# A perceiver on one core: the third layer's attention and bank as two streams over all eight tiles

**Profile.** How to read it: one execution, slowest core, us unless ns; L and a number is a source line. 1 busy time by engine, 2 the same in 40 slices (tenths; PEclk the granted TensorE clock), 3 DMA queues, 4 the chain that set the end, 5 groups by cost and what they waited for, 6 DMA issues and landing times. The chain is left out here.

```text
span 2440.3 us, 25078 instructions
## 1 busy us (share of the span) xinstructions
PE 1795.4 (74%) x9382; PEld 1340.3 (55%) x9382; DVE 890.7 (36%) x3085; ACT 636.7 (26%) x1435; POOL 143.6 (6%) x150
## 2 busy tenths in 40 slices
PE   4979797982898299238797979846999377763994
PEld 3757566672676155126575757545888255542773
DVE  5454535235000455864343433330110344452111
ACT  1424242330221135142324242322222022220210
POOL 0000000003000314000000000001000200002002
PEclk9989898785899599557888898977999655555997
DMA  4010101005342310001000000014554200002442
GB/s 189 1 43 1 43 1 43 1 1 229 126 143 83 87 29 1 0 0 39 1 20 1 20 1 1 1 39 166 181 181 160 61 17 18 18 9 87 139 138 84
DMA packets 58891, 146.61 MB, mean 60 GB/s; under 512 B 16182, under 2 KB 40787, under 8 KB 50195
## 3 DMA queue, kind: packets, MB, share of 16 engines
q1 hardware_dynamic: 54162, 132.43, 16.0%
q0 software_dynamic: 4608, 12.59, 1.6%
HBM read 124.09 MB, written 20.89 MB: 59 GB/s over the span
## 5 line engine op out<-in xcount | busy, mean ns | idle before, releaser
L344 PE MATMUL PS<-work 128*128 128x256 f32 (+7 forms) x3904 | 683.1, 332 | 24.3 <-PEq L269 10.9
L344 PEld LDWEIGHTS PS<-work 128*128 128x128 f32 (+2 forms) x3904 | 555.7, 180 | 163.9 <-issue 48.1
L344 PE MATMUL PS<-params,work 128*128 128x256 f32 (+2 forms) x1056 | 265.5, 405 | 20.3 <-DVE X L1421 19.6
L344 PEld LDWEIGHTS PS<-params,work 128*128 128x128 f32 x1056 | 189.4, 202 | 94.7 <-issue 71.5
L1179 ACT ACTIVATE work<-PS,work 128x256 f32<-128x256 f32 (+2 forms) x248 | 121.6, 490 | 375.6 <-PE PS L344 375.6
L432 DVE TENSOR_TENSOR work<-PS,work 128x512 f32<-128x512 f32 x128 | 88.4, 690 | 236.5 <-PE PS L391 236.3
L391 PE MATMUL PS<-work 64*128 64x256 f32 (+1 forms) x512 | 158.3, 444 | 2.2 <-DVE work L578 2.2
L344 PE MATMUL PS<-work,params 128*128 128x128 f32 (+4 forms) x480 | 136.7, 452 | 26.7 <-DMA work<-ctxT 21.0
L950 POOL DMA_INDIRECT slots_in<-XN_all,work x48 | 50.3, 1048 | 1528.7 <-DVE work L1071 1515.0
L464 ACT ACTIVATE work<-work,maxes 128x256 f32<-128x256 f32 x256 | 118.6, 504 | 57.4 <-DVE maxes L440 57.4
L1197 DVE TENSOR_TENSOR work<-PS,work 128x256 f32<-128x256 f32 (+2 forms) x78 | 33.0, 423 | 255.0 <-PE PS L344 255.0
(11 more groups left out here) (333 smaller groups left out, 1962.1 us busy)
## 6 DMA issues: line engine op xcount, KB each, us to landing
work<-l2f_experts SPq DMA_DIRECT2D x28, 1024.0 KB, 5.3
work<-l0f_experts SPq DMA_DIRECT2D x14, 1024.0 KB, 5.3
work<-l3f_experts SPq DMA_DIRECT2D x14, 1024.0 KB, 5.2
slots_out<-work SPq DMA_DIRECT2D x68, 128.0 KB
work<-ctxT SPq DMA_DIRECT2D x16, 512.0 KB
work<-slots_in SPq DMA_DIRECT2D x62, 128.0 KB, 2.1
params<-params_a SPq DMA_DIRECT2D x1, 5696.0 KB, 22.0
params<-params_e SPq DMA_DIRECT2D x1, 4354.0 KB, 30.2
```

The costliest lines, as they stand in the source:

```text
L344: last = nc.tensor.matmul(out_, lhsT(i), rhs(i), start=(first and i == 0), stop=(last_ and i == n - 1))
```

**Old kernel.**

- median of 3 runs: 2442.19 us (2428.31 to 2457.57)
- profiled execution: 2442.78 us
- its span: 2440.3 us
- busy in the span: TensorE: 1795.4 us (74%)
- VectorE: 890.7 us (36%)
- ScalarE: 636.7 us (26%)
- GpSimd: 143.6 us (6%)

**Computes.**

```python
def _L2_xattn_ref(query, key, value, mask, Wq, bq, Wk, bk, Wv, bv, Wo, bo):
    q = _proj_heads(query, Wq, bq)      # 16 heads of width 16
    k = _proj_heads(key, Wk, bk)
    v = _proj_heads(value, Wv, bv)
    scores = jnp.einsum('bhqd,bhkd->bhqk', q, k) / jnp.sqrt(jnp.asarray(DK, q.dtype))
    scores = jnp.where(mask[:, None, None, :], jnp.asarray(-1000000000.0, scores.dtype), scores)
    p_attn = jax.nn.softmax(scores, axis=-1)
    ctx = jnp.einsum('bhqk,bhkd->bhqd', p_attn, v)
    ctx = ctx.transpose(0, 2, 1, 3).reshape(query.shape[0], -1, NH * DK)
    return ctx @ Wo.T + bo

def _L2_attn_ref(q, k, v):              # a bank of 2048 keys and values
    scores = jnp.einsum('btd,nd->btn', q, k)
    sqrt_n = jnp.sqrt(jnp.asarray(scores.shape[-1], scores.dtype))
    norm = jnp.linalg.norm(scores, axis=-1, keepdims=True)
    gated = jax.nn.gelu(scores / norm * sqrt_n, approximate=False)
    return jnp.einsum('btn,no->bto', gated, v)

x = x + _L2_xattn_ref(_layernorm(x, axis=-1), ctx_1024, ctx_1024, mask_BxS2_bf0, ...)
x = x + _L2_attn_ref(_layernorm(x, axis=-1), L2_attn_k, L2_attn_v)
```

**Modification.** The lane programs of the third layer and the block ahead of them go; one block with programs for all five engines takes their place. Attention now runs as one stream through all eight tiles, then the bank as a second one.

- The eight masks are loaded by one transfer, ahead of the context; context, keys, values, masks and spread queries have two buffers each. GpSimd fills the ones, makes the masks and spreads the queries.
- x is normalised, transposed and multiplied for the queries by groups of four tiles ahead of the first unit.
- A unit is one head pair with both batches: 64 units. TensorE's order per unit is: transposes of u, scores of u+2, mixes of u-1, and then, by the place r of the unit in its tile, keys of the next tile (r = 0, 1), transposes of the last tile's result (2), its projection (4), values of the next tile (5, 6).
- After the last unit, x is normalised again by groups and the bank runs tile by tile: gated transposes of t, scores of t+1, mix of t. Squares and gelu go by quarters of 512 columns, the copies of the transposed quarters by turns to ScalarE and VectorE.
- The helper class `Free` moves out of `b2_tensor` unchanged.

The diff, cut to its core:

```diff
-    for L in LANES:
-        L.XN, L.XNT = work(D), work(DC, P)
...
+    QUERIES_APART = [work(32, SEQ), work(32, SEQ)]
+    CTXT, KT2 = ([work(DC, 512), work(DC, 512)] for _ in range(2))
+    GATED, GATED_T = (REGION[:, n * 2048:(n + 1) * 2048] for n in range(2))
...
+    def e2_load(sp):
+        sp.dma_start(RAW_B, dram["mask_b"].rearrange("(t p) k -> p t k", p=P)).then_inc(S("mask"), 16)
+        for t in range(TILES):
+            if t >= 2:
+                sp.wait_ge(S("l2x v"), 2 * (t - 1))
+            sp.dma_start(CTXT[t % 2].rearrange("p c t -> p (c t)"), stacked("ctxT", t)).then_inc(S(f"ctxT {t % 2}"), 16)
...
+    def e2_pool(pool):
...
+                for b in range(2):
+                    at = 8 * (2 * blk + b)
+                    nc.gpsimd.tensor_tensor(
+                        QUERIES_APART[t % 2][:, at:at + 8, :],
+                        QT2[:, blk, t * P + SEQ * b:t * P + SEQ * (b + 1)].unsqueeze(1).broadcast_to([P, 8, SEQ]),
+                        K["headmask"].unsqueeze(2).broadcast_to([P, 8, SEQ]), ALU.mult).then_inc(S("l2x queries"), 1)
...
+    def e2_vector(dve):
...
+        for u in range(UNITS_E + PAIRS):
+            t, r = u // PAIRS, u % PAIRS
+            if u < UNITS_E:
+                maximum(u)
+            if r == 1 and t:
+                divide(t - 1)
+                if t == TILES:
+                    norm(0, "l2a")
+            if r == 6 and t:
+                add(t - 1, "l2x", SIDE[1][:, 0:D], E["l2x_bo"])
+            if r == 7 and t + 1 < TILES:
+                keep_values(t + 1, 0)
+            if r == 0 and 0 < t < TILES:
+                keep_values(t, 1)
+        norm(1, "l2a")
...
+    def e2_scalar(act):
...
+        for u in range(UNITS_E + 4):
+            t, r = u // PAIRS, u % PAIRS
+            if 1 <= u <= UNITS_E:
+                keep_turned(u - 1)
+            if u < UNITS_E:
+                exps(u)
+            if r in (1, 2) and t + 1 < TILES:
+                keep_keys(t + 1, r - 1)
+            if r == 3 and t:
+                keep_o(t - 1)
...
+    def e2_tensor(pe):
...
+        for i in range(DC):
+            keys(0, i)
+        for b in range(2):
+            values(0, b)
+        for g in range(GROUPS):
+            turn_normed(g, "l2x", SIDE)
+            queries(g)
+        scores(0)
+        scores(1)
+        for u in range(UNITS_E + 5):
+            t, r = u // PAIRS, u % PAIRS
+            if u < UNITS_E:
+                turn(u)
+            if u + 2 < UNITS_E:
+                scores(u + 2)
+            if 1 <= u <= UNITS_E:
+                mix(u - 1)
+            if t + 1 < TILES and r in (0, 1):
+                keys(t + 1, r)
+            if t and r == 2:
+                turn_o(t - 1)
+            if t and r == 4:
+                project(t - 1)
+            if t + 1 < TILES and r in (5, 6):
+                values(t + 1, r - 5)
...
+        turn_normed(0, "l2a", MIXES)
+        pe.wait_ge(S("l2a xnT"), DC)
+        bank_scores(0)
+        turn_normed(1, "l2a", MIXES)
...
+        for t in range(TILES):
+            turn_gated(t)
+            if t + 1 < TILES:
+                bank_scores(t + 1)
+            bank_mix(t)
...
-        @block.vector
-        def _(dve):
-            for L in LANES:
-                nc.vector.memset(L.V, 1.0)
...
-    lanes_block(e_load, e_vector, e_scalar, e_tensor)
```

**Outcome.** The kernel now needs 6.5% less time.

The changed kernel takes 2306.46 us (median of four runs, 2278.15 to 2328.37) where the kernel before takes 2447.15 beside it (four runs): ratio 0.935, 95% interval 0.923 to 0.947. The ratio is not that of the two medians: two of the four runs of the changed kernel, the profiled one (2328.37) among them, fell in a slower state of the chip and are left out of it. In a second set of runs the ratio was 0.941 (0.934 to 0.949). I had said 2344, and 2318 to 2385: the direction was right, the gain was larger than the range.

What follows compares the result with a forecast made beforehand. TensorE was taken as the bound, idle or low-clocked for part of the third layer. Its terms 31 + 234 + 25 + 128, less 2, gave 416 us against 514.7, 99 less: 2344 us for the kernel, range 2318 to 2385.

Steps and rivals of the forecast that it cites:

- The diff adds and removes practically no product: Third layer: units are cut differently but hold the same products, only the order changes; at most some 145 us to gain.
- Attention, 234 us forecast: Third layer's attention: 64 units of 2.57 (164.5), keys and values 50, o and projection 9.6, handing over 9.6 us.
- hand-overs: Attention: six more steps per tile at about 0.2 us each, 9.6 us in all.
- The ring over ScalarE: Attention: ScalarE's copy and exponentials between two sets of transposes take 2.1 us, under the unit's 2.57, so hidden.
- The 0.24 wait: TensorE's wait in a 5.37 us full-clock round of the kernel before, used to size attention's handing over per step.
- Start, 31 us forecast: From the layer's border to attention: load, first keys and values, normalised X, transposes, queries, first scores and chain; 31 us.
- Crossing, 25 us forecast: Between attention's last mix and the bank's first gated transposes: 25 us, of which 12 idle, once instead of four times.
- Bank, 128 us forecast: Bank stream: first tile 18, six of 16.7, last without scores 9.5 us; squares to gelu hidden under the mix.
- The low clock (1): Attention stays at 1.2 GHz after the start's wait: +195 us at worst, 2539 us; chance 4%.
- The look-ahead (2): Attention: look-ahead fails and each unit takes the whole chain, 4.2 us; +104, 2448 us, no change; chance 4%.
- Nothing of the bank was exposed (3): Bank's norm and gelu outlast the mix (+20), or VectorE's extra steps delay units (+16): 2360 to 2385 us; chance 17%.
- More is won: First load lands at once and handing over costs nothing: 2318 to 2325 us; chance 7%.

Runs made afterwards that it cites:

- the run in one half: Changed kernel with mixes in runs of two products, both batches written to partitions 0 to 63 from the third tile on; layer 387.6 us.
- the lanes with the new cut: Kernel before with its two lanes and order kept, but units of one head pair with both batches; layer 473.8 us, whole-kernel ratio 0.984.
- without the keys: Changed kernel with the second tile's keys made at places r = 3, 4 of the first tile instead of 0, 1; layer 370.0 us.

**Where the prediction was right and where it was wrong.**

- **Wrong: "The diff adds and removes practically no product ... but still hold two products of 256 columns, four transposes and eight small mixes".** The count was right, the price was not: I carried the mixes' 1.11 us from the earlier trace rows into a unit that writes to both halves. What the runs showed in its place is a mix of 0.58 us instead of 1.04, since its products into different halves overlap: 64 x (1.04 - 0.58) = 29 us of TensorE's time at full clock, about 23 of the layer by the run in one half, and 41 in the lanes, where part of it ran at the low clock. A row of the kernel before had it, in the stream of the layer before, where sixteen instructions of double width go to both halves in 0.61 us. I took from that stream only its clock and its look-ahead:

```profile
941.79 0.61 PE L1459 MATMUL PS<-work 128*64 128x34 f32 x16
```

- **Attention, 234 us forecast, 192 measured** (1155.40 to 1347.4). Mixes 29 as above; scores and transposes 1.54 in my unit, 1.39 measured, 9.6 (the lanes with the new cut still have 1.54, so this goes with the stream); hand-overs 9.6 forecast, about 2.6 measured (16 units without side work, 0.16 longer). Against that stand 1 us more for keys and values (7.30 a tile instead of 7.14), 1.7 for the low clock in the first unit and 2 for two waits on exponentials in the last tile (1.15 and 0.90). The scores of the first two units I had counted twice, in the start and here, 2 us: 234 - 29 - 9.6 - 7 + 1 + 1.7 + 2 - 2 = 191, and 1 us stays open. The ring over ScalarE, 2.1 us in the forecast and "cover, not bound", had the right size: units without side work are 2.07 to 2.22 us apart, and there it is the bound, since TensorE's own unit fell under it. The 0.24 wait that I carried over belongs to the lanes, and it stands there in the lanes with the new cut as well.
- **Start, 31 us forecast, 31.3 measured.** Right as a sum. The first product waits for the context until 1130.44, 6.0 us after its load was issued, within the 3.9 to 8 given (the earlier trace rows have 3.89, not 3.85, from issue to first product).
- **Crossing, 25 us forecast, 24.6 measured** (1347.4 to 1372.03), with waits of 9.2 us where I said 12, 6.3 of them ahead of the gated transposes.
- **Bank, 128 us forecast, 122.0 measured.** A tile is 15.57 instead of 16.7: I added rows, and a row of the timeline lasts past the start of the next one. From start to start transposes, scores and mix are 1.79 + 6.87 + 6.91 = 15.57.
- **What remained of the sum.** With the mixes in one half the layer would be about 370 + 23 = 393 (an estimate, from the run above), against 416. So about half of the 46 us by which the layer was missed is the cut's, which stood nowhere in the sum; the rest is the stream's, by the terms above. It is worth about 514.7 - 393 = 122 us with mixes at the old price and 104 with mixes at the new one, where I forecast 99.
- **The rivals.** The low clock (1) was there for about 5 us and did not take hold, with and without the keys. The look-ahead (2) works, and its price without it, 4.2 us a unit, was right. Nothing of the bank was exposed (3): no wait inside it until the last tile, and VectorE's extra steps held up no unit in four. "More is won" (4) is what happened, further than its 2318 and mostly by another mechanism: of its two sources the hand-overs did cost little (2.6 us of 9.6), but the first load did not land at once, and the mixes were in neither.
- **"The rest of the kernel ... unchanged"** holds for the code, not for the time: 1925.6, 1956.7 and 1907.8 us in three executions. It makes the spread of the whole, not the gain.

**What to carry to other kernels.**

A product's price depends on where its neighbours write: small products of 64 output rows that go to both halves of PSUM's partitions by turns cost about half (0.58 against 1.04 us for sixteen), so when a change re-cuts units, look at each output's partitions and at what stands next to it, not only at the count of products. For a sum, take distances between starts from a stretch where the engine is never idle; durations of merged rows add up to more than the stretch. Where one stage is changed, compare that stage's own time: it repeated to 0.1 us in two executions where the whole kernel moved by 50. For a gain of a few microseconds read its parts too, since the clock alone moved the crossing by 1.5 us.

**What the runs showed of the hardware that I had not expected.**

- **Halves of PSUM's partitions.** Sixteen float32 products of 17 columns: 1.04 us in one half, 0.83 with one change of half, 0.59 with three changes, 0.58 with seven.
- **GpSimd holds up VectorE's small instructions.** In the changed kernel a sign of 128x2 elements, 0.17 us otherwise, starts at 1177.31 and lasts 1.00 us; GpSimd's four multiplications run until 1178.28:

```profile
1174.24 4.04 POOL L1895 TENSOR_TENSOR work<-work,constants 128x512 f32<-128x512 f32 x4
...
1177.31 1.00 DVE L1935 TENSOR_SCALAR work<-work 128x2 f32<-128x2 f32 x1
```

  The sign ends as the multiplication does, and with the multiplications on VectorE no sign lasts over 0.171. The Trainium skill ("GPSIMD Engine Reference", section Specifications) says that the two engines share their interfaces to SBUF and contend for some forms of VectorE's instructions; these rows agree that they contend, and show it for a form with one input of two columns. It cost nothing in the tiles here (24.67 us with and without it), where two units of look-ahead cover it, and up to 1.9 us at the first unit, by 0.2 us of wait and the low clock behind it; where one unit of look-ahead is left, a unit with such a sign (0.63 us, at 1213.24) took 4.69 us instead of 4.17.
- **The low clock after a wait has no one length**: 21 us after 2.96, 10 after 2.36, 4 to 5 after 2.08, at the start of three forms of the same attention; 5 after 2.94 with one unit of look-ahead, and none after 1.86 with the queries on VectorE. The cause stays open.
